# An attention and mixture-of-experts layer on one core: expert weights split into high and low parts during attention and kept in DRAM

### What is the reference?

```python
HEADS, TOP_K, HID = 16, 2, [256, 512, 768, 1024, 256, 512, 768, 1024]

def cond(x, emb):                                  # attention
    scale, shift = split(emb @ W_emb + b_emb, 2)
    xn = rms_norm(x, g_norm) * (1 + scale) + shift
    q, k, v = heads(xn @ W_qkv)
    q, k = rms_norm(q, g_q), rms_norm(k, g_k)
    o = softmax(q @ k.T * d ** -0.5) @ v
    return o + o @ W_out

def ffn(x):                                        # x: [8*256, 512]
    h = x @ down_w + down_b                        # 256 features
    logits = x @ router_w + router_b - COST_LAMBDA * cost
    topv, topi = top_k(softmax(logits), TOP_K)
    gate = softmax(topv)
    out = 0
    for k in range(TOP_K):
        mask = one_hot(topi[..., k])
        acc = sum(gelu(gelu(h * mask[e]) @ w1[e] + b1[e]) @ w2[e] + b2[e] for e in range(8))
        out = out + acc * gate[..., k]
    out = out + 0.1 * (gelu(gelu(h) @ shared_w1 + shared_b1) @ shared_w2 + shared_b2)
    return out @ up_w + up_b + (gelu(x) @ core_w + core_b)

result = x + ffn(cond(x, cond_2048))
```

### What was edited?

During attention GpSimd alone splits all weights of the mixture (the shared expert's, all expert blocks' and the up projection's), in 44 halves of 512 elements a partition. For each half SyncE loads it into `half_src` (two buffers), GpSimd copies it to the high part and subtracts for the low part in `half_split` (one buffer), and SyncE stores both to DRAM (`split_scratch`); GpSimd waits for that store before its next half. Six halves belong to each of the first seven sequences, at fixed places between the squares of the q and k chunks (1, 2, 1 and 2 halves), and two are left for the end. GpSimd's additions of the output biases to `resid` move to attention too. In the second block both parts are loaded from DRAM straight into a ring of 12 slots of 8 KB a partition, eleven blocks before the first expert and the rest as experts end, all from SyncE's queue, which also carries the token tiles; `wst` and all splitting of weights by ScalarE, VectorE and GpSimd are gone there.

```diff
--- before.py
+++ after.py
     MAXT = 2 * NB * SEQ // ST + E
-    RING = 9
+    RING = 12
+    UNIT = 512
     VW = DH + 1
...
     ght_dram = nc.dram_tensor("ght_scratch", [P, NB, LC * SEQ], F32).ap()
+    NHALF = 2 * (NEB + 2)
+    split_dram = nc.dram_tensor("split_scratch", [P, NHALF, 2, UNIT], F32).ap()
...
             router_bias = sb("router_bias", [P, E])
+            half_src = sb("half_src", [P, 2, UNIT])
+            half_split = sb("half_split", [P, 2, UNIT], F32R)
+            bias_out = sb("bias_out", [P, 2, D])
...
+            halves = [a["s_w"].rearrange("p (h n) -> p h n", n=UNIT)[:, w, :] for w in range(2)]
+            halves += [a["e_w"][:, k, w, :] for k in range(NEB) for w in range(2)]
+            up_rows = a["up_w"].rearrange("(c p) n -> p c n", p=P)
+            halves += [up_rows[:, c, :] for c in range(LC)]
...
+            HALVES_AFTER = (1, 2, 1, 2)
+            PER_SEQ = sum(HALVES_AFTER)
+            N_LAST = NHALF - PER_SEQ * (NB - 1)
...
+                def load_half(u):
+                    if u >= 2:
+                        sp.wait_ge(p_half_lo, u - 1)
+                    sp.dma_start(half_src[:, u % 2, :], halves[u]).then_inc(d_half[u % 2], 16)
+                def store_half(u):
+                    sp.wait_ge(p_half_lo, u + 1)
+                    sp.dma_start(split_dram[:, u, :, :], half_split[:].bitcast(F32)).then_inc(d_split, 16)
+                load_half(0)
+                load_half(1)
+                sp.dma_start(bias_out[:, 0, :], a["up_b"].partition_broadcast(P)).then_inc(d_bias, 16)
+                sp.dma_start(bias_out[:, 1, :], a["core_b"].partition_broadcast(P)).then_inc(d_bias, 16)
                 sp.wait_ge(p_const, P_ZEROS)
...
                 for b in range(NB):
+                    for u in range(PER_SEQ * b, PER_SEQ * (b + 1) if b + 1 < NB else NHALF):
+                        store_half(u)
+                        if u + 2 < NHALF:
+                            load_half(u + 2)
                     sp.wait_ge(a_ghT, b + 1)
...
                 sp.wait_ge(d_ght, 16 * NB)
+                sp.wait_ge(d_split, 16 * NHALF)
                 sp.wait_ge(d_yzero, 16)
...
+                def split_half(u):
+                    pool.wait_ge(d_half[u % 2], 16 * (u // 2 + 1))
+                    if u >= 1:
+                        pool.wait_ge(d_split, 16 * u)
+                    pool.tensor_copy(half_split[:, 0, :], half_src[:, u % 2, :]).then_inc(p_half_hi, 1)
+                    pool.wait_ge(p_half_hi, u + 1)
+                    pool.tensor_tensor(half_split[:, 1, :], half_src[:, u % 2, :], half_split[:, 0, :].bitcast(F32),
+                                       ALU.subtract).then_inc(p_half_lo, 1)
...
                             pool.tensor_tensor(q, q, g_b, ALU.mult).then_inc(p_gq, 1)
+                        if b >= 1:
+                            for u in range(sum(HALVES_AFTER[:n]), sum(HALVES_AFTER[:n + 1])):
+                                split_half(PER_SEQ * (b - 1) + u)
                     if b >= 2:
                         scatter(pool, b - 2)
+                    if b == 1:
+                        pool.wait_ge(d_bias, 32)
+                        pool.tensor_tensor(bias_out[:, 0, :], bias_out[:, 0, :], bias_out[:, 1, :], ALU.add).then_inc(p_bias, 1)
+                        pool.wait_ge(p_bias, 1)
+                    if b >= 1:
+                        pool.wait_ge(v_xs, TB * (b + 1))
+                        pool.wait_ge(a_ssx, TB * (b + 1))
+                        for i in range(0 if b == 1 else b * TB, (b + 1) * TB):
+                            pool.tensor_tensor(resid[:, i, :], resid[:, i, :], bias_out[:, 0, :], ALU.add).then_inc(p_bias, 1)
+                for u in range(PER_SEQ * (NB - 1), NHALF):
+                    split_half(u)
                 scatter(pool, NB - 2)
             @block.scalar
...
                         split_x(b + 2)
+                    dve.wait_ge(p_bias, 1 + TB * (b + 1))
                     for t in range(TB):
...
-            wst = [sb(f"wst{r}", [P, max(NBK[r::2]), 2, LC * BLK]) for r in range(2)]
-            ring = pair("ring", [P, RING, 2, LC * BLK])
+            ring_t = sb("ring", [P, RING, 2, 2, LC * BLK], F32R)
+            ring = ring_t[:, :, :, 0, :], ring_t[:, :, :, 1, :]
             SHARED_SLOT = RING - 1
...
             sb1_col = sb("sb1_col", [P, HB])
-            bias_out = sb("bias_out", [P, 2, D])
-            w_up = pair("w_up", [P, LC * D])
+            w_up_t = sb("w_up", [P, LC, 2, D], F32R)
+            w_up = w_up_t[:, :, 0, :], w_up_t[:, :, 1, :]
             count_i = sb("count_i", [P, E], I32)
...
             YR = 4
-            y_got = ghT_f[:].rearrange("p q (r k l) -> p (q r) k l", r=YR // 2, k=2)
-            gxT = wst[0][0:KX].rearrange("p k w n -> p (k w n)")[:, 0:NT * P]
-            upst = wst[0][:, NBK[0]].rearrange("p w n -> p (w n)")
...
+            y_got = ghT[0][:].bitcast(F32).rearrange("p q (r k l) -> p (q r) k l", r=YR // 2, k=2)
+            gxT = ghT_f[0:KX].rearrange("p q n -> p (q n)")
...
-            we_count = [16 * sum((n + 1) // 2 for n in NBK[e % 2 + (2 if e >= 2 else 0):e + 1:2]) for e in range(E)]
-            def we_sem(e):
-                return d_we[e] if e < 2 else d_we[2 + e % 2]
...
-            def load_expert(eng, e):
-                for k in range(0, NBK[e], 2):
-                    m = min(2, NBK[e] - k)
-                    eng.dma_start(wst[e % 2][:, k:k + m, :, :],
-                                  a["e_w"][:, B0[e] + k:B0[e] + k + m, :, :]).then_inc(we_sem(e), 16)
...
+            def load_blocks(eng, k0, k1):
+                for e in range(E):
+                    lo, hi = max(k0, B0[e]), min(k1, B0[e + 1])
+                    for k in range(lo, hi):
+                        eng.dma_start(ring_t[:, k % RING, :, :, :].rearrange("p w s n -> p (w s n)").bitcast(F32),
+                                      split_dram[:, 2 * k + 2:2 * k + 4, :, :].rearrange("p w s n -> p (w s n)")).then_inc(d_we[e], 16)
...
-                for w, name in ((0, "s_w1"), (1, "s_w2")):
-                    sp.dma_start(wst[1][:, MAXB - 1, w, :].rearrange("p (c n) -> p c n", c=2),
-                                 a[name].rearrange("(c p) n -> p c n", p=P)).then_inc(d_ws, 16)
+                sp.dma_start(ring_t[:, SHARED_SLOT, :, :, :].bitcast(F32), split_dram[:, 0:2, :, :]).then_inc(d_ws, 16)
                 with nc.allow_non_contiguous_dma(reason="columns of biases"):
...
                 load_gh(1)
-                load_expert(sp, 0)
-                load_expert(sp, 1)
+                load_blocks(sp, 0, B0[2])
                 with nc.allow_non_contiguous_dma(reason="columns of biases"):
                     sp.dma_start(b1_col[:], a["e_b1"].rearrange("(c p) -> p c", p=P)).then_inc(d_misc, 16)
-                sp.dma_start(bias_out[:, 0, :], a["up_b"].partition_broadcast(P)).then_inc(d_misc, 16)
-                sp.dma_start(bias_out[:, 1, :], a["core_b"].partition_broadcast(P)).then_inc(d_misc, 16)
                 sp.dma_start(corr_rhs[E:2 * E, :], a["e_b2"]).then_inc(d_misc, 16)
                 sp.dma_start(corr_rhs[2 * E:KX, :], a["s_b2"].unsqueeze(0)).then_inc(d_misc, 16)
-                sp.dma_start(upst.rearrange("p (c n) -> p c n", c=LC),
-                             a["up_w"].rearrange("(c p) n -> p c n", p=P)).then_inc(d_misc, 16)
                 load_gh(2)
                 load_gh(3)
+                load_blocks(sp, B0[2], RING - 1)
+                sp.dma_start(w_up_t[:].bitcast(F32), split_dram[:, NHALF - LC:NHALF, :, :]).then_inc(d_up, 16)
                 sp.wait_ge(d_slots, 16 * 2 * NT)
...
                             skip_runtime_bounds_check_because="T is a tile of expert e, which has at most REGION // ST"))).then_inc(d_xs, 16)
+                    if e >= 1:
+                        k0 = RING - 1 if e == 1 else RING + B0[e - 1]
+                        k1 = min(RING + B0[e], NEB)
+                        if k0 < k1:
+                            sp.wait_ge(e_y, first[e] * 2 + Y0)
+                            load_blocks(sp, k0, k1)
...
-                def split_lo(n, src, slot):
-                    for w, hi_ready in ((0, a_whi), (1, v_whi)):
-                        pool.wait_ge(hi_ready, n + 1)
-                        pool.tensor_tensor(ring[1][:, slot, w, :], src[:, w, :], ring[0][:, slot, w, :].bitcast(F32),
-                                           ALU.subtract).then_inc(p_wlo, 1)
-                def expert_lo(e):
-                    for k in range(NBK[e]):
-                        split_lo(1 + B0[e] + k, wst[e % 2][:, k], (B0[e] + k) % RING)
                 scatter(pool, NB - 1)
-                expert_lo(0)
-                pool.wait_ge(v_ulo, 1)
-                pool.wait_ge(p_wlo, 2 * B0[1])
-                load_expert(pool, 2)
-                expert_lo(1)
-                pool.wait_ge(p_wlo, 2 * B0[2])
-                load_expert(pool, 3)
-                for e in range(2, E):
-                    expert_lo(e)
```

(100 more changed lines are left out.)

### What did one profiled run look like?

One profiled execution on the slowest core, in us unless ns is written; L12 is line 12 of the kernel. 1 busy time (PEld: TensorE's weight loads), 2 busy tenths in 40 slices (PEclk: granted clock), 3 DMA queues, 4 the chain that ended last, 5 costly groups with the idle time before them and its releaser, 6 DMA issues. The chain is left out here.

```text
span 916.5 us, 15008 instructions
## 1 busy us (share of the span) xinstructions
PE 800.0 (87%) x5521; PEld 722.8 (79%) x5521; DVE 610.4 (67%) x1313; ACT 398.2 (43%) x710; POOL 211.4 (23%) x195
## 2 busy tenths in 40 slices
PE   4769999999999999999999988567778678899698
PEld 4648888889889889989888888567677677899565
DVE  2687858857857768668668574576567576554477
ACT  2573554554644554644644543333433333344111
POOL 0212011211211211211211201113354555100373
PEclk9989999999999999999999989878879878999879
DMA  7547000000000000000000000295232411111155
GB/s 225 182 165 252 1 13 1 20 16 2 24 12 2 24 13 2 24 12 1 24 12 2 35 1 19 70 280 208 69 113 95 161 46 46 47 46 46 46 162 172
DMA packets 43055, 61.63 MB, mean 67 GB/s; under 512 B 10841, under 2 KB 31210, under 8 KB 41970
## 3 DMA queue, kind: packets, MB, share of 16 engines
q1 hardware_dynamic: 32762, 38.00, 12.9%
q0 software_dynamic: 4512, 17.31, 5.5%
q10 hardware_dynamic: 5720, 5.51, 1.7%
HBM read 36.16 MB, written 24.64 MB: 66 GB/s over the span
## 5 line engine op out<-in xcount | busy, mean ns | idle before, releaser
L822 PE MATMUL ps_pv<-v_rows,att 128*128 128x96 f32 x1024 | 132.8, 274 | 5.4 <-ACT att L423 5.2
L822 PEld LDWEIGHTS ps_pv<-v_rows,att 128*128 128x128 f32 x1024 | 126.1, 193 | 7.2 <-issue 7.2
L591 DVE TENSOR_REDUCE rowmax<-ps_s 128x2 f32<-128x512 f32 x128 | 88.2, 690 | 48.4 <-PE ps_s L778 48.3
L423 ACT ACTIVATE att<-ps_a 128x512 f32<-128x512 f32 x128 | 76.3, 596 | 85.2 <-PE ps_a L803 85.2
L1269 DVE CAST hid_hi<-hid_f 128x256 fp32r<-128x256 f32 x118 | 60.8, 516 | 69.3 <-ACT hid_f L1182 68.4
L347 POOL TENSOR_TENSOR sq<-qkraw 128x512 f32<-128x512 f32 x32 | 35.9, 1122 | 307.5 <-ACT qkraw L401 307.4
L1418 PE MATMUL ps_s<-ring_hi,hid_hi 128*128 128x256 f32 x220 | 70.7, 321 | 40.9 <-DVE hid_lo L1271 40.9
L711 PE MATMUL ps_mm<-w_qkv_hi,xt_hi 128*128 128x512 f32 x180 | 82.0, 456 | 12.6 <-DVE xt_lo L530 8.1
L1418 PEld LDWEIGHTS ps_s<-ring_hi,hid_hi 128*128 128x128 f32 x220 | 45.9, 208 | 46.4 <-DVE hid_lo L1271 40.5
L1129 POOL TENSOR_TENSOR ring_lo<-wst,ring_hi 128x512 fp32r<-128x512 f32 x40 | 53.9, 1374 | 93.7 <-ACT ring_hi L1174 91.7
L1271 DVE TENSOR_TENSOR hid_lo<-hid_f,hid_hi 128x256 fp32r<-128x256 f32 x118 | 70.9, 601 | 5.0
(11 more groups left out here) (293 smaller groups left out, 2171.7 us busy)
## 6 DMA issues: line engine op xcount, KB each, us to landing
wst<-in_e_w POOLq DMA_DIRECT2D x7, 1024.0 KB, 5.4
y_scratch<-gh_tok SPq DMA_DIRECT2D x1, 6400.0 KB, 21.9
gh_tok<-slots_scratch SPq DMA_DIRECT2D x21, 256.0 KB, 2.7
y_scratch<-y_slots ACTq DMA_DIRECT2D x21, 256.0 KB, 2.2
resid<-in_x SPq DMA_DIRECT2D x8, 512.0 KB, 6.8
out<-resid SPq DMA_DIRECT2D x16, 256.0 KB, 2.3
ght_scratch<-sq SPq DMA_DIRECT2D x8, 256.0 KB, 2.0
ghT_f<-ght_scratch SPq DMA_DIRECT2D x4, 512.0 KB, 7.1
```

The costliest lines, as they stand in the source:

```text
L423: act.activation(att[:, h % 4, :], b_a[h % 2][:], ACT.Exp).then_inc(a_exp, 1)
L591: dve.tensor_reduce(rowmax[:, (h // HG) % 2, :, h % HG], b_s[h % 2][:].rearrange("p (t k) -> p t k", t=TB), AX.X, ALU.max).then_inc(v_max, 1)
L822: mm = pe.matmul(b_pv[:, o:o + PVW], att[:, h % 4, k * SEQ + t * P:k * SEQ + (t + 1) * P], v_rows[:, k, h * VW:h * VW + PVW], start=k == 0 ...
```

### What were the times without the change?

| | before |
|---|---|
| median of 3 runs | 916.74 us (915.05 to 919.96) |
| profiled execution, span | 916.5 us |
| TensorE busy | 800.0 us (87%) |
| VectorE busy | 610.4 us (67%) |
| ScalarE busy | 398.2 us (43%) |
| GpSimd busy | 211.4 us (23%) |
| DMA | 61.63 MB, mean 67 GB/s |
| HBM read / written | 36.16 / 24.64 MB |

### Did it help?

New time over old: 1.0221, so slower.

| | before | after |
|---|---|---|
| median | 915.9 us (915.05 to 919.96, 4 runs) | 938.9 us (938.47 to 941.18, 4 runs) |
| ratio, 95% interval | | 1.0221 [1.0179, 1.0264] |
| profiled execution, span | 916.5 us | 938.8 us |
| TensorE / VectorE busy | 800.0 / 610.4 us | 788.1 / 593.1 us |
| ScalarE / GpSimd busy | 398.2 / 211.4 us | 386.3 / 233.1 us |

The account below looks back on a forecast made before the run. It took attention as bound by TensorE and the experts as held by GpSimd delaying VectorE's casts. 916.7 - 51 + 8 + 20 = 894, less a few us of the shared expert's stage, gave 888 us, range 862 to 915 us.

Parts of the forecast that it names:

- a few us of the shared expert's part: Shared expert's stage: a few us less, taking the summed 894 us to the forecast 888 us.
- The row: Attention: VectorE's reductions from PSUM, at 676 to 694 ns, don't seem slowed by GpSimd.
- The 20 us for attention: Attention: VectorE's sums wait some 3 us for GpSimd in each of seven sequences, 20 us added.
- rounds of 6 us: Attention, GpSimd: copy and subtraction about 2.6 us, store about 3 us; two rounds, 12 us, must fit in 8.7 us.
- The 51 us of the experts: Experts: without GpSimd's interference 733 matmuls need 88.5 us instead of 140 us, so 51 us go.
- the rate that the sum used: Experts, 800 to 857 us with GpSimd idle: TensorE issues 472 matmuls in 57 us without a gap.
- The 8 us for the loads: Experts: longer loads ahead of the first token tile and a queue shared with later tiles, estimated 8 us added.
- 58 us of loads: Before the first token tile: about 15 MB and 2 MB of padding, 58 us at a large transfer's rate.
- The rival it named: Attention: rounds of 8 us delay VectorE and slow its casts, costing 70 us, 940 us in all; slower given 0.11.

### Why was the prediction wrong?

It said 888 us, from 916.7 - 51 (experts free of GpSimd) + 8 (longer loads) + 20 (attention) and a few us of the shared expert's part. Measured were 938.9 us after 915.9.

**The main cause: GpSimd's new instructions hold up VectorE in attention.** Attention grew by 46.3 us. With GpSimd's copies, subtractions and bias additions cut to one column, and every load, store and wait kept, it ended 39.6 us earlier (588.0 instead of 627.6 us; 581.3 before). VectorE's instructions that read two operands from SBUF stand until the GpSimd instruction beside them is over: on average the low part of y (the attention output) took 2214 instead of 687 ns, the norms of the heads 493 instead of 225 ns, the router's sum of the chosen experts 1071 instead of 175 ns. TensorE was busy 96% of attention before, so little of that could be hidden. Over six sequences that took 396.0 us before and 423.6 us after, moving the bias additions gave back 13.5 us and moving one half of each sequence away from the head norms 5.2 us more; the last 8.9 us came back only with all of GpSimd's work cut, and that they are the router's sums is argued from TensorE's wait behind them (12.3 against 4.3 us).

**The step that failed: attention's interference was judged by the wrong instructions.** The prediction saw the mechanism in the experts, where a 280 ns cast took up to 2718 ns beside GpSimd, and put it at nothing in attention because the reductions there kept 676 to 694 ns; in its place stand the 39.6 us above. The row was true and stayed true (672 to 696 ns after), but it was a kind of instruction that GpSimd left alone here. The instructions with two inputs in SBUF were not looked at, and the trace of the kernel before held a sign of it in attention itself: the router's copy of 128x8 elements took 1.14 us beside a multiplication of GpSimd and 0.17 us without one. The page "SBUF — State Buffer" of the Trainium skill, section "SBUF: two separate sides", names two inputs in SBUF as one condition of an exclusive lock between VectorE and a GpSimd instruction that reads SBUF; the trace agrees, with the reductions at 676 ns on one side and the head norms' 1.32 us beside a subtraction on the other.

**The moved bias additions weren't counted at all.** The change moves GpSimd's additions of the output biases from the experts into attention. They are 17 instructions beside 88 copies and subtractions, but stood beside the low part of y, for which TensorE waits. With them moved to the first half of each sequence the kernel took 922.2 us (ratio 1.0069 [1.0045, 1.0092] instead of 1.0221), and attention ended 20.9 us earlier.

**The 20 us for attention were argued by a cause that is nearly absent.** The prediction had rounds of 6 us that would delay VectorE's sums by 3 us in each of seven sequences. A round took 5.0 us (two halves behind one chunk began at 231.94 and 236.98 us), and VectorE waited for the squares once in all, 9.0 us in the first sequence. There the first store stood behind the 6400 KB fill of y_scratch in the same queue and GpSimd waited 12.5 us. With the fill in another queue that wait was 3.4 us and the first sequence 7.1 us shorter, though the kernel's time (934.5 us, ratio 1.0203 [1.0152, 1.0255]) doesn't tell it apart from the changed kernel's.

**The 51 us of the experts were right in kind, and 35.3 us in size.** VectorE's cast there now takes 283 to 297 ns always, and from 820 to 880 us 494 matmuls run in 60 us without a gap, the rate that the sum used. The missing 16 us lie in the experts' first 120 us, where TensorE issues 804 matmuls, which at that rate are 98 us: it waits 9.3 us for tiles of tokens behind block loads, and its granted clock is 0.93 there. With the blocks in another queue the experts took 174.5 instead of 180.6 us.

**The 8 us for the loads were too few.** The first expert started 13.7 us later after the end of attention, and with the experts' missing 16 us, if all of them are put to the loads, they cost near 30 us. The prediction reckoned 58 us of loads and took them as nearly hidden behind the shared expert's part; but that part lasted 57.8 us before, the loads and the padding must be over before the first tile can be asked for, and it was asked for 67.6 us after the end of attention. With six instead of eleven blocks ahead of it the first expert started after 56.5 us instead of 71.5, and the kernel took 926.6 us (ratio 1.0076 [1.0046, 1.0107]); so the start hangs on the bytes. In a queue of their own the eleven blocks changed it by 0.6 us only, but there TensorE stood 25.2 us for the shared expert's inputs instead, so how much the order in the queue would give by itself stays open.

**The rival it named came to the right time by half a cause.** It was 940 us, with rounds of 8 us and slower casts. The rounds were shorter than forecast (5.0 us), so half of its reason wasn't there and the match with 938.9 us is partly luck: VectorE's slower instructions, with the later start of the experts, were enough.

The idea itself isn't what made the kernel slower. With the bias additions early, and one half of each sequence moved from beside the head norms, the changed kernel took 913.7 us, ratio 0.9914 [0.9884, 0.9944].

### What carries over to other kernels?

Before giving idle GpSimd work to a stage, list VectorE's instructions in it that read two operands from SBUF or copy within SBUF, and ask for which of them TensorE waits; a row that shows one kind of instruction undisturbed says nothing of the others, while a small one whose longest time is several times its shortest is a sign. Then place GpSimd's instructions beside VectorE's reductions and its reads of PSUM: here the same 17 additions were worth 1.5% of the kernel by their place alone. And when loads are moved ahead of a stage, count the bytes that stand before its first small transfer: a second queue doesn't make them fewer, and here it moved the wait to another load.

### What did the runs show of the hardware?

VectorE's instruction doesn't get slower in proportion to its length. Small ones that met a GpSimd subtraction of 1.27 us ended with it: the head norms' 225 ns became 1.32 us, and the router's sum of 128x16 elements 1.25 us instead of 175 ns. In the low part of y, of each two instructions of 687 ns one stood for two additions in a row and took 3.5 to 3.7 us, although its record begins 0.4 to 0.6 us before the first addition. A fill of 6.4 MB that had nothing to do with the weights delayed the first 512 KB store behind it in the queue so far that GpSimd stood for 12.5 us (3.4 us with the fill in another queue). And of the 34 MB of loads and stores of the halves, the some 30 MB that fall into the last seven sequences (80 GB/s) cost them nothing: 457.2 us with them and GpSimd's work cut to one column, 459.0 us before the change.
